# Scatter-adds ordered by a table of counts, pads at fixed rows, and another order in the last token pair

**Trace summary.** The page is one execution under the profiler, slowest core; times in us unless marked ns, Lnnn a source line. Parts: engine busy times, 40 slices in busy tenths (PEclk is TensorE's granted clock), DMA queues, the critical chain, the costliest instruction groups (busy, mean ns, idle before and its releaser), DMA issues.

```text
span 528.5 us, 11703 instructions
## 1 busy us (share of the span) xinstructions
PE 475.5 (90%) x3348; PEld 303.7 (57%) x3349; DVE 348.4 (66%) x779; ACT 183.2 (35%) x370; POOL 183.9 (35%) x183
## 2 busy tenths in 40 slices
PE   6985989999998998979569999999999999999981
PEld 5552857676767675756225555555555555555550
DVE  2568799898989898978244655555655555555550
ACT  2684646464655574632121111111111111111110
POOL 2010317171717171642002333334333434433432
PEclk9997999999998999989779999999999999999996
DMA  7991246565757565656743455544455544455542
GB/s 245 414 390 58 82 144 226 165 224 167 227 165 243 162 200 172 213 197 243 227 140 81 65 86 102 92 81 81 82 93 88 99 81 81 82 86 90 102 64 40
DMA packets 59709, 77.68 MB, mean 147 GB/s; under 512 B 12064, under 2 KB 32672, under 8 KB 59168
## 3 DMA queue, kind: packets, MB, share of 16 engines
q1 hardware_dynamic: 51504, 58.43, 36.3%
q0 software_dynamic: 8176, 18.88, 18.3%
HBM read 47.33 MB, written 29.96 MB: 146 GB/s over the span
## 4 chain that ended last, share of the span: by engine, by line
PE 52%; DVE 24%; DMA 8%; SPq 5%; issue 5%; ACT 3%; POOL 1%; POOLq 0%; DVEq 0%; ACTq 0%
PE g_ps L1397 13%; PE d_ps L1414 13%; PE u_ps L1397 12%; DVE wr L822 5%; PE u_ps L1275 4%; DMA wr<-x 3%; DMA out<-rows,meta 3%; SPq L273 3%; PE xt_ps L1275 2%; PE sim_ps L1405 2%; PE g_ps L1275 2%; DVE wr L931 2%; DVE wr L917 2%; DVE mask L972 2%; DVE stats_x L886 1%
## 5 line engine op out<-in xcount | busy, mean ns | idle before, releaser
L1414 PE MATMUL d_ps<-wr,stage 128*128 x351 | 82.1, 379 | 0.9 <-DVE stage L873 0.9
L1397 PE MATMUL u_ps<-wr,slots_t 128*128 x468 | 82.4, 313 | 0.0
L1397 PE MATMUL g_ps<-wr,slots_t 128*128 x468 | 76.5, 313 | 4.8 <-issue 3.3
L534 POOL DMA_INDIRECT out<-rows,meta x39 | 60.8, 1558 | 52.6 <-DVE rows L1175 38.2
L462 POOL TENSOR_TENSOR stage<-act_h,stage 128x352 f16<-128x352 f32 x39 | 32.9, 842 | 106.5 <-ACT stage L678 106.5
L1316 PE MATMUL d_ps<-ws,hid_t 128*128 128x512 f16 x240 | 59.0, 401 | 10.9 <-POOL hid_t L451 6.2
L1397 PEld LDWEIGHTS g_ps<-wr,slots_t 128*128 128x128 f16 x468 | 43.5, 97 | 41.5 <-issue 21.9
L873 DVE COPY stage<-sim_ps 128x768 f16<-128x768 f16 x39 | 21.8, 558 | 61.4 <-PE sim_ps L1405 61.4
L1275 PE MATMUL u_ps<-ring,ws 128*128 128x256 f16 x480 | 58.0, 277 | 3.3 <-DVE act_h L850 3.2
L1175 DVE TENSOR_SCALAR rows<-d_ps,meta,ffn_gate 128x512 f32<-128x512 f32 x39 | 31.6, 810 | 42.6 <-DMA out<-rows,meta 24.2
L678 ACT ACTIVATE stage<-act_h 128x352 f16<-128x352 f32 x39 | 19.4, 496 | 114.0 <-DVE act_h L867 114.0
(11 more groups left out here) (188 smaller groups left out, 613.8 us busy)
## 6 DMA issues: line engine op xcount, KB each, us to landing
stage<-wsrc SPq DMA_DIRECT2D x64, 272.0 KB, 2.9
ring<-slots_d SPq DMA_DIRECT2D x160, 64.0 KB, 3.2
wr<-ssrc SPq DMA_DIRECT2D x4, 1088.0 KB, 20.6
wr<-xT SPq DMA_DIRECT2D x4, 1024.0 KB, 14.1
wr<-x SPq DMA_DIRECT2D x8, 512.0 KB, 5.2
x_d<-wr SPq DMA_DIRECT2D x16, 256.0 KB, 4.1
rows<-x_d SPq DMA_DIRECT2D x16, 256.0 KB, 3.5
out<-rows SPq DMA_DIRECT2D x16, 256.0 KB, 3.0
```

The lines of the kernel that those rows point to most:

```text
L534: pool.indirect_dma_start(out=out, out_offset=bass.IndirectOffsetOnAxis(meta[:, 1 - r, 0:1].bitcast(i32), 0), in_=rows[:, 1 - r, :], in_of ...
L1397: mm = pe.matmul(ps[:, 0:F], xs[:, a, c, :], w[:, b, at + c * F:at + (c + 1) * F], start=(c == 0 and i == 0), stop=(c == HC - 1 and i == 2))
L1414: mm = pe.matmul(d_ps[:, p, :], act_t[:, p, a, c, :], w[:, b, DOWN + c * H:DOWN + (c + 1) * H], start=(c == 0 and i == 0), stop=(c == FC - ...
```

**Old kernel.**

- median of 3 runs: 527.97 us (526.62 to 530.68)
- the profiled execution: time, span: 530.51 us, 528.5 us
- busy: TensorE, VectorE, ScalarE, GpSimd: 90%, 66%, 35%, 35%
- chain that ended last: TensorE, VectorE, DMA, SyncE's queue: 52%, 24%, 8%, 5%
- first matmul of the slot loop (the chain): 277.15 us
- rows added to the output: one wait of VectorE's scaling for it, in total: 24.2 us over 23 tiles

**Reference program.**

```
x = x + tanh(g_xattn) * attention(layernorm(x), ctx)      # softmax over normalized similarities
h = layernorm(x)
scores = softmax(h @ gate_weight.T)
topk_w, topk_idx = top_k(scores, 2);  topk_w /= sum(topk_w)
g = silu(einsum('th,efh->tef', h, w_gate)) * einsum('th,efh->tef', h, w_up)
y = einsum('te,teh->th', cw, einsum('tef,ehf->teh', g, w_down))   # cw: topk_w at the two chosen experts
y = y + swiglu_shared(h)                                          # hidden width 704
x = x + tanh(g_ffn) * y
```

**Patch.** Each expert's span now begins with one tile of pad rows at a fixed place, and its rows follow; an expert's first slot tile begins early enough that its last ends with the last row. So the pads no longer depend on the counts, and are stored in steps 1 to 3. The scatter-adds of even and odd tiles count on two semaphores; an add waits for the counts that stand for it in a table (`add_after`), which cover the tiles of preceding experts, and no longer for all tiles ahead of it. VectorE works that table out after the other tables. In the last pair, work is put in another order on every engine.

```diff
-        pad_rows = sb("pad_rows", [1, E], i32)
+        add_after = sb("add_after", [1, 2, TABLE], i32)
+        shift = sb("shift", [1, 2, E + 1], fp32)
...
+            def write_pads(e):
+                sp.dma_start(slots_d[e * SPAN:e * SPAN + P, :], pad_row.bitcast(fp32)).then_inc(cleared, 16)
...
+                load_eighth(i + c - 3)
+                load_eighth(i + c - 2)
+                if m == NPAIR - 2:
+                    load_x1(m, 0)
+                    load_x1(m, 1)
+                load_eighth(i + c - 1)
+                if 1 <= m <= 3:
+                    for e in range(3 * m - 3, 3 * m):
+                        write_pads(e)
...
-                    sp.wait_ge(rows_added, 16 * (s - 1))
+                    sp.wait_ge(rows_added[r], 8 * (s - r))
...
             i = STEP_FIRST[NPAIR - 1] + STAGES
-            load_x1(NPAIR - 2, 0)
-            load_x1(NPAIR - 2, 1)
             for u in range(4):
                 load_eighth(i + u)
-            sp.wait_ge(tables_ready, 1)
-            for e in range(E):
-                write_pads(e)
             store_out(NPAIR - 2, 0)
             load_eighth(i + 4)
+            load_eighth(i + 5)
             store_out(NPAIR - 2, 1)
-            load_eighth(i + 5)
+            load_eighth(i + 6)
+            load_eighth(i + 7)
             load_x1(NPAIR - 1, 0)
-
-            sp.wait_ge(cleared, 32)
-            sp.wait_ge(pads_written, 16 * E)
+            load_eighth(i + 8)
+            load_x1(NPAIR - 1, 1)
+
+            sp.wait_ge(tables_ready, 1)
+            sp.wait_ge(cleared, 16 * (E + 2))
             sp.wait_ge(slots_scattered[0], 64 * 4)
             sp.wait_ge(slots_scattered[1], 64 * 4)
             sp.wait_ge(up_ready, SHARED_UNITS - THIRDS)
             regroup(0, 0)
+            load_eighth(i + 9)
+            load_eighth(i + 10)
             regroup(1, 1)
-            load_eighth(i + 6)
-            load_x1(NPAIR - 1, 1)
-            for u in range(i + 7, EXPERT_CHUNKS):
-                load_eighth(u)
...
@@ GpSimd
             scatter(NPAIR - 1, 0)
+            third_low_half(NPAIR - 1, 0)
             scatter(NPAIR - 1, 1)
-            for k in range(THIRDS):
-                third_low_half(NPAIR - 1, k)
+            third_low_half(NPAIR - 1, 1)
+            third_low_half(NPAIR - 1, 2)
+            pool.wait_ge(order_ready, 1)
...
+                        earlier = [pool.value_load(add_after[0:1, p, ds(s - 1, 1)], min_val=16, max_val=16 * TABLE)
+                                   for p in range(2)]
...
-                        pool.wait_ge(rows_added, 16 * (s - 1))
+                        for p in range(2):
+                            pool.sem_inc(pool_held, 1)
+                            pool.wait_ge(rows_added[p], earlier[p])
...
@@ ScalarE, last pair
+            third_tanh(m, 0)
             split_eighth(i)
+            split_eighth(i + 1)
             exp_router(m)
-            third_tanh(m, 0)
-            for u in range(1, 5):
+            for u in range(2, 6):
                 split_eighth(i + u)
             third_high(m, 0)
-            for u in range(5, 8):
-                split_eighth(i + u)
+            split_eighth(i + 6)
+            split_eighth(i + 7)
             third_tanh(m, 1)
             split_eighth(i + 8)
             third_high(m, 1)
+            third_tanh(m, 2)
             split_eighth(i + 9)
-            third_tanh(m, 2)
-            split_eighth(i + 10)
-            split_eighth(i + 11)
             third_high(m, 2)
-            for u in range(i + 12, EXPERT_CHUNKS):
+            for u in range(i + 10, EXPERT_CHUNKS):
                 split_eighth(u)
...
@@ VectorE: a table after the others, one row of 40 tiles
+            def slot_order():
+                tick(dve.tensor_tensor(past_end, past, counts_b, ALU.mult))
...
+                tick(dve.tensor_reduce(tab[:, 3, :], past_end, AX.X, ALU.add))
...
+                dve.tensor_scalar(add_after[:, :, :], numbers, 16.0, 16.0, ALU.mult, ALU.max)\
+                   .then_inc(order_ready, 1)
...
@@ VectorE, last pair
             route_choose(m)
+            half_low_half(m - 1)
             weight_low(i)
-            route_place(m)
             third_gate(m, 0)
-            half_low_half(m - 1)
+            weight_low(i + 1)
             third_hidden(m, 0)
-            weight_low(i + 1)
-            slot_tables()
             weight_low(i + 2)
             weight_low(i + 3)
+            route_place(m)
             shared_out(m - 1, 0)
             weight_low(i + 4)
+            weight_low(i + 5)
             shared_out(m - 1, 1)
-            weight_low(i + 5)
+            weight_low(i + 6)
+            weight_low(i + 7)
             third_gate(m, 1)
-            weight_low(i + 6)
+            weight_low(i + 8)
             third_hidden(m, 1)
-            weight_low(i + 7)
+            slot_tables()
             third_gate(m, 2)
-            weight_low(i + 8)
             third_hidden(m, 2)
             weight_low(i + 9)
             half_low_half(m)
-            for u in range(10, 13):
-                weight_low(i + u)
+            weight_low(i + 10)
+            weight_low(i + 11)
+            slot_order()
+            dve.wait_ge(order_ready, 1)
             slot_tokens_out(0, 0)
+            weight_low(i + 12)
             weight_low(i + 13)
...
@@ TensorE, last pair
             router_logits(m)
             third_gate(m, 0)
-            router_ranks(m)
             third_up(m, 0)
             pair_down(m - 1, 0)
+            router_ranks(m)
             pair_down(m - 1, 1)
```

More of the change, by code:

```diff
@@ L182, in flamingo_block @@
         iota_s = sb("iota_s", [1, TABLE], fp32)
-        tab = slots_t[0:1, 0, 1, :, :].rearrange("p c n -> p (c n)").bitcast(fp32)[:, 0:3 * TABLE]\
-            .rearrange("p (k s) -> p k s", k=3)
+        tab = slots_t[0:1, 0, 1, :, :].rearrange("p c n -> p (c n)").bitcast(fp32)[:, 0:6 * TABLE]\
+            .rearrange("p (k s) -> p k s", k=6)
         tile_expert = sb("tile_expert", [1, TABLE], i32)
         tile_row = sb("tile_row", [1, TABLE], i32)
-        pad_rows = sb("pad_rows", [1, E], i32)
+        add_after = sb("add_after", [1, 2, TABLE], i32)
+        shift = sb("shift", [1, 2, E + 1], fp32)
         misc = pb("misc", [P, 512], fp32)
@@ L219, in flamingo_block @@
         out_stored = [sem(f"out_stored{t}") for t in range(2)]
-        cleared, rows_added = sem("cleared"), sem("rows_added")
+        cleared = sem("cleared")
+        rows_added = [sem(f"rows_added{r}") for r in range(2)]
         slots_scattered = [sem(f"slots_scattered{g}") for g in range(2)]
         meta_loaded = [sem(f"meta_loaded{r}") for r in range(2)]
-        pads_written = sem("pads_written")
         slots_regrouped = [sem(f"slots_regrouped{r}") for r in range(2)]
@@ L247, in flamingo_block @@
         router_max_ready, counts_ready = sem("router_max_ready"), sem("counts_ready")
-        slots_ready, tables_ready = sem("slots_ready"), sem("tables_ready")
+        slots_ready, tables_ready, order_ready = sem("slots_ready"), sem("tables_ready"), sem("order_ready")
         pool_order, constants_made = sem("pool_order"), sem("constants_made")
@@ L372, in _ @@
             sp.wait_ge(constants_made, 10)
-            sp.dma_start(slots_d[E * SPAN:SLOT_ROWS, :], pad_row.bitcast(fp32)).then_inc(cleared, 16)
             sp.dma_start(out[T:T + P, :], pad_row[:, TAIL:ROW].bitcast(fp32)).then_inc(cleared, 16)
@@ L419, in _ @@
             sp.wait_ge(out_stored[1], 16 * NPAIR)
-            sp.wait_ge(rows_added, 16 * SLOT_TILES)
+            sp.wait_ge(rows_added[0], 16 * (SLOT_TILES // 2 + 1))
+            sp.wait_ge(rows_added[1], 16 * (SLOT_TILES // 2))
         @block.gpsimd
@@ L442, in _ @@
             pool.iota(tile_expert[:, :], [[1, TABLE]], base=0, channel_multiplier=0).then_inc(constants_made, 1)
-            pool.iota(pad_rows[:, :], [[SPAN, E]], base=0, channel_multiplier=0).then_inc(constants_made, 1)
+            pool.memset(shift[:, 0, E:E + 1], float(E * SPAN)).then_inc(constants_made, 1)
             pool.wait_ge(constants_made, 10)
@@ L524, in slot_step @@
                 if not (isinstance(s, int) and s == 0):
+                    if not (isinstance(s, int) and s < 3):
+                        earlier = [pool.value_load(add_after[0:1, p, ds(s - 1, 1)], min_val=16, max_val=16 * TABLE)
+                                   for p in range(2)]
                     pool.wait_ge(rows_ready, NTILE + s)
@@ L529, in slot_step @@
                         pool.wait_ge(out_stored[1], 16 * NPAIR)
-                    else:
-                        pool.wait_ge(rows_added, 16 * (s - 1))
+                    elif isinstance(s, int) and s == 2:
+                        pool.wait_ge(rows_added[0], 16)
+                    else:
+                        for p in range(2):
+                            pool.sem_inc(pool_held, 1)
+                            pool.wait_ge(rows_added[p], earlier[p])
                     pool.sem_inc(pool_held, 1)
@@ L535, in slot_step @@
```

(44 more changed lines are left out.)

**Effect.** New time over old: 0.972, so faster.

The kernel after took 519.7 us in the median of four runs (514.3, 514.6, 524.7 and 527.6), the kernel before 529.3 us beside it; the ratio is 0.972 (95% interval 0.966 to 0.978). That ratio is taken from the lower two runs alone, because the comparison leaves out what lies over 1.5% above the fastest run; six more runs of the same kernel are on record (513.3 and 522.8; and, in a later experiment, 514.9 twice, 526.0, 526.5). So its ten runs fall in two groups, five at 513.3 to 514.9 us and five at 522.8 to 527.6, and where the groups come from is part of what follows.

What follows compares the result with a forecast made beforehand. The prediction took TensorE to bound the kernel once the routed experts' loop runs. About 12 us from the passage and about 1.5 at the end made 13.5 off 528: 514.5 us, range 508 to 521.

Steps and rivals of the forecast that it cites:

- the pads no longer hold the load queue: Passage to the loop: eight pad stores hold the load queue 8.01 us ahead of the last weight loads; storing early frees it.
- the larger wait: Passage: TensorE's 6.19 us wait for a hidden half, put to the load queue held by pad stores; to be taken away.
- the second long wait: Passage: TensorE's 4.66 us wait for a hidden half, also put to the load queue; to be taken away.
- The size of the passage: From the last token pair to the loop: 14.4 us of waits and some 5 of slow matmuls go, 7 return; about 12 gained.
- the 5 us of slow matmuls: Passage: matmuls that ran slower after a wait (12 of 512 columns took 4.96 us); some 5 us to be taken away.
- the split of the last expert's weights: Passage, ScalarE: still waits for the last scatters, a few microseconds later than before; part of the 7 us given back.
- The order table: Passage: the new table adds an estimated 2.5 us ahead of the first slot tile's transposition; part of the 7 us.
- The loop has nothing to give to looser ordering of the adds: Routed experts' loop: TensorE bounds it, its waits are fractions of a microsecond, so looser scatter-adds gain nothing there.
- The gain of 1.5 us at the end: Kernel's end: the last scatter-add waits until 520.78 us though its rows are ready at 519.06; gains about 1.5 us.
- The strongest way to the other side: Lined-up tables, scatters, regroups, splits give back the passage; GpSimd's register loads delay hidden halves 0.2 us a tile, 8 us: about 536.

**Why the prediction was right, and where it was not.**

The time came out near the forecast of 514.5 us (median of the first four runs 519.7), but that it came so close is partly luck. Of ten runs of the kernel after, five took 513.3 to 514.9 us; the other five took 522.8 to 527.6, above the range's upper end of 521. The passage from the last pair's router logits to the first gate of the slot loop was to gain 12 us and gained 6.5 and 8.1 in the two profiles. The lower group is where it is because the loop, which was to give nothing, gave 7.0 us there; in the upper group nothing made up for the missing part.

**The main cause: the pads no longer hold the load queue.** The prediction read the eight pad stores, 8.01 us on SyncE's queue ahead of the first tiles and the last weight loads, as what kept TensorE waiting between the last pair and the loop. For the larger wait that was right. In the kernel before, a weight load behind the pads holds a split on ScalarE, and the hidden half stands behind that split, for which GpSimd and then TensorE (6.19 us) wait:

```profile
254.22 0.46 SPq L300 DMA_DIRECT2D stage<-wsrc  x1
257.64 0.66 ACT L642 ACTIVATE wr<-stage 128x544 f16<-128x544 f32 x1 [9.41 <-DMA stage<-wsrc]
258.20 0.61 ACT L664 ACTIVATE hid_t<-act_h 128x512 f16<-128x512 f32 x1
258.89 1.15 POOL L451 TENSOR_TENSOR hid_t<-act_h,hid_t 128x512 f16<-128x512 f32 x1 [12.19 <-ACT hid_t L664]
```

With the pads moved alone, the kernel took 521.4 us against 530.2, ratio 0.983 (0.980 to 0.986), and the passage from the last pair's logits to the loop's first gate fell from 51.1 to 42.7 us. The 6.19 us wait went; the second long wait, which the prediction put to the pads as well, stayed (4.70 us where it was 4.66), since the last four weight loads come behind the first tiles' loads there too. The new order of the last pair with the pads left in their old place took 533.1 us, slower than the kernel before by 0.6% (0.3 to 0.9). On top of the pads, with each add still waiting for the one before, it shortens the passage by 1.8 us, from 42.7 to 40.8, but the time by no more than the runs spread (520.7 against 521.4).

**The size of the passage: mis-sized.** The prediction took 19.4 us of waits and slow matmuls away and gave 7 back, 12 in sum; the passage gained 6.5 and 8.1 us in the two profiles. What was too small is the part given back. In the profile of 524.74 us TensorE still waits 6.24, 2.02 and 3.69 us there, 11.95 in sum (in that of 514.90 us 4.59, 1.98 and 3.69). And of the 5 us of slow matmuls some stay: the twelve of 256 columns behind the first wait take 2.74 us, at a granted clock of 0.50 from 250 to 255 us, where they took 1.47 before. The largest wait stands behind one that the prediction named, but left almost nothing for in its 7 us: the split of the last expert's weights, which waits 7.06 us for the last scatters, now stands ahead of the second third's tanh on ScalarE. With these splits moved behind the gates, the passage took 40.1 us, 4.5 less, though 1.7 of them came back in the loop's first tile. The order table was forecast at 2.5 us; it takes 2.25 us on VectorE (260.16 to 262.41 us), and without it the passage is 2.1 to 3.8 us shorter.

**The loop has nothing to give to looser ordering of the adds, since TensorE's waits in it are fractions of a microsecond: wrong.** The step failed in reading TensorE's gaps of up to 0.4 us in the loop, 3.0 us in sum from 290 to 490 us, as all that was to be won there. They are the visible part of a ring. In the kernel before, a tile takes 6.1 us, where it takes 5.86 in a run without gaps: the gate of a tile comes 4.0 us behind the start of the last scatter-add, that add comes 0.9 us behind the scaled rows, and the rows end 1.2 us behind the gate before. Where the add came later behind its rows, the tile got longer (1.02 us in the kernel after: 6.20; 1.10 us with a scratch tile cleared on GpSimd ahead of each add: 6.24), with the 4.0 us unchanged. The link sits in TensorE's program, at the register load of the expert number ahead of the gate: the change without its table of counts (each add waits for the one before) took 520.7 us; with TensorE's register loads taken out of it (expert 0's weights for every tile) the gaps vanished and it took 513.3 us, and with the loads kept and TensorE's loop written out 516.6.

The traces have these register loads themselves (TENSOR_LOAD, on TensorE's sequencer, PEldq). In the run of 524.74 us the timeline of one tile reads

```profile
453.75 1.56 POOL L546 DMA_INDIRECT out<-rows,meta  x1 [1.43 <-issue]
...
454.33 1.83 SPq L370 DMA_DIRECT2D ring<-slots_d  x4
...
457.85 1.96 PE L1433 MATMUL g_ps<-wr,slots_t 128*128 x12 [0.46 <-issue]
```

and the load ahead of this gate (shortest, median and longest in ns, first and last start in us) takes 1.07 us:

```profile
L1455 PEldq TENSOR_LOAD <-tile_expert x1: 1071/1071/1071, 456.1 to 456.1; - x1
```

In the run of 514.90 us the gate comes 3.2 us behind the add, and its load takes 0.31 us (the timeline, then the load):

```profile
452.69 1.55 POOL L546 DMA_INDIRECT out<-rows,meta  x1 [1.59 <-DMA out<-rows,meta]
...
454.43 1.86 SPq L370 DMA_DIRECT2D ring<-slots_d  x4
...
455.91 1.95 PE L1433 MATMUL g_ps<-wr,slots_t 128*128 x12
...
457.17 0.81 DVE L1211 TENSOR_SCALAR rows<-d_ps,meta,ffn_gate 128x512 f32<-128x512 f32 x1 [1.68 <-issue]
```

```profile
L1455 PEldq TENSOR_LOAD <-tile_expert x1: 310/310/310, 454.4 to 454.4; - x1
```

All of TensorE's register loads from 340 to 490 us, two for each tile, first of the run of 524.74 us, then of that of 514.90:

```profile
L1455 PEldq TENSOR_LOAD <-tile_expert x48: 297/604/1092, 341.9 to 487.1; - x48
```

```profile
L1455 PEldq TENSOR_LOAD <-tile_expert x52: 297/302/434, 340.5 to 489.6; - x52
```

What makes a load long is its distance from the last add. Over the ten profiles that have TensorE's loads, those from 290 to 490 us that start 2.0 to 2.75 us behind the start of an add take 0.62 to 1.20 us; those that start less than 1.75 or more than 3.25 us behind it take 0.30 to 0.32. VectorE's loads show the same (0.53 to 1.14, and 0.30 to 0.32). The long ones end 3.35 us behind the add in the mean, and in the eight profiles of the longer pace every gate from tile 13 to 37 starts 0.63 to 0.73 us behind the end of its load: that is the constant 4.0 us. In the run of 514.90 us the loads start early enough to stay at 0.30 us. There VectorE's load for the scaled rows meets that stretch more often (from 290 to 490 us 27 of 33 loads take over 0.5 us, against 17 of 32 in the run of 524.74 us), so that the rows and the add come late, and the pace of 5.86 us keeps. With the branch, the load at the head of the loop's body starts 1.1 us ahead of its gate in that pace, and with the loop written out at least 1.5 us: so the loop's branch moves it towards the long stretch. That full DMA engines as such hold the load isn't borne out: in the run of 524.74 us their share is 0.8 to 1.2 in the mean from 2.0 us ahead of the gate until 0.5 us behind its start, longer than the loads are held. What in the add holds them is open.

The change acts on this ring in two ways. Its table's loads and waits on GpSimd put the add at 1.02 us behind the rows, so the loop takes 233.4 us, 3.0 more than before: that is the upper group. And in the lower group the ring opens: from tile 10 on, adds are issued 2.6 to 3.4 us ahead of the gate, which then keeps 5.86 us a tile and 223.5 us in all, 7.0 less than before. Against the change without the table (520.7 us), the table of counts thus gains 6 to 7 us in one run and costs 2 to 7 in another. In none of the profiles of kernels without the table was the ring open, as long as TensorE had its loop and its loads (six profiles, loops of 230.3 to 236.6 us). That overlapping adds alone open it isn't borne out: with the adds of even and odd tiles going to two arrays, so that they may overlap, and no register loads on GpSimd, the loop stayed at 230.3 us (519.1 us in all). What opens the ring in one run and not in another is left open.

Once TensorE's loads are out of the way, the order of the adds does matter: with them taken out and each add waiting for the one before, GpSimd waits 66.8 us for adds from 280 to 480 us (8.1 us with the loads in place), and from tile 12 on a tile takes 6.00 us, not 5.86. An estimate from these two: looser adds are worth 0.14 us a tile there, some 3.6 us over 26 tiles. No run tried the two together.

**The gain of 1.5 us at the end: wrong.** The last add was forecast to go when its rows are ready. In the profile of 524.74 us it still waits 1.89 us (rows ready at 512.74, add at 514.63), and the stretch behind the last gate stayed at 21.2 us. In that of 514.90 us it goes 0.99 us behind its rows, but these wait 4.50 us, by the profile for a load that SyncE issues only behind an earlier add, and the stretch is 22.1 us. The experts' rows, counted from the inputs (513, 580, 535, 473, 529, 466, 489, 511), fill 36 of the 39 tiles; the last three hold pads alone, and for tiles behind the last expert the table names all tiles ahead.

**The strongest way to the other side** had two parts. That the whole passage is given back didn't come. The two register loads on GpSimd for each add cost something, though not by the hidden halves: 0.12 us later adds, and a tile 0.08 us longer, in the upper group.

**What to carry to other kernels.**

A store that only prepares the place, like padding, belongs on a queue long before the loads that the critical path awaits: make its place independent of the data, so that it can go early. A small recurring gap on the busiest engine with no visible waiter is to be measured as a distance from events on other engines: a constant distance (here 4.0 us behind each add) points to a ring that shares of busy time don't show. Register loads and branches in the program of the engine that sets the pace can be the link of such a ring; their times stand in the trace, under the line that makes them, and a run without them prices the link.

**What the runs showed of the hardware.**

A register load of an expert number from SBUF took TensorE or VectorE 0.30 us, and 0.5 to 1.2 us where it started 2.0 to 2.75 us behind the start of an indirect scatter-add of 128 rows. A TensorE program with a loop of two tiles and such a load at its head showed gaps of 0.2 to 0.5 us at every second tile, though its matmuls waited for no semaphore that came late; the loads or the branch taken out, each alone, ended that. The Trainium skill (Advanced Engine Details and Errata, section Control Flow Timing) gives about 51 ns for a branch and 108 ns for a compare and branch. The gaps here are larger than either, and with the branch kept but the loads taken out tiles 3 to 12 took 5.85 to 5.86 us each, so the branch alone added nothing that shows; no run here measures its own time.

The Trainium skill (Runtime: NRT & Kernel Launch, section Instruction fetch mechanics) says that a taken branch to a target outside the instruction window stalls for a fetch. No stall of that kind shows in this loop: in those same tiles 3 to 12 the branch was taken four times at no cost, and in the run of 514.90 us, with the loads in place, the tiles from 10 on took 5.85 to 5.87 us but for one of 5.94. Whether its target lies outside that window no run here shows.

The same program took 513 to 515 or 523 to 528 us; the two profiles, one of each group, differ by the pace of the slot loop, and one of them changed pace within the run (at tile 10 of 39). The kernels with serial adds that were made for the experiments kept within 3.0 us from run to run; the kernel before went from 525.1 to 531.9 us in its widest series.
